# A two-layer convolution and attention kernel: the last conv's copies, PA's copies and the next image's statistics in another order

## The chip, the cores and the metric

The kernel runs on the eight cores of one Trainium2 chip. Each core computes two of the sixteen images by itself; the cores exchange nothing. The metric is the device time of the slowest core, in microseconds. Three runs of the kernel before gave a median of 904.98 us (904.19 to 907.15).

## The reference, cut to what matters

An image is 256 channels by 64 x 64 pixels (4096 columns). Both layers have the form x = x + L(gn(x)), where gn normalises groups of 8 channels by their mean and variance over all pixels.

```python
# layer 0: linear attention over the pixels
xn = rmsnorm(gn(x), g_norm)
q, k, v = split(W_qkv @ xn)
out = softmax_d(q) . (softmax_n(k) . v) * scale
x = x + rmsnorm(W_out @ out + b_out, g_out)
# layer 1: ReLU attention over 64 heads of 8 channels; 32 of them read the projection itself,
# 32 read it after a 5x5 depthwise conv and an 8x8 mix within the head
qkv = w_qkv @ gn(x)
agg = mix(depthwise5x5(qkv))
t = concat(qkv, agg); q, k, v = relu(t_q), relu(t_k), t_v
out = (q . (k^T v)) / (q . sum(k))
x = x + batchnorm(w_proj @ out)
```

## The kernel before, in words

The columns of an image are cut into 8 chunks of 512 (NC). Channels lie on the 128 partitions in two halves (KT). The order of the work is written out by hand, one program for each engine with semaphores between them: TensorE (PE), VectorE (DVE), ScalarE (ACT), GpSimd (POOL), and SyncE (SP), which issues every DMA. An engine works strictly through its own list, so an instruction that waits holds up all behind it.

For each image the program runs layer 0 (`chunk0` on PE and DVE, `normalise` on ACT, `prepare` on POOL) and then layer 1 in two pairs. A pair (`attend1` and `finish` on each engine) has these stages:

1. Projections of q, k and v (L1569). The results go to the tile QKV.
2. The direct turn (L1516, L1526), nine units, for the heads that read the projection itself.
3. The conv stretch. There are 12 convs (CONVS: four quads of k, v, q, so conv n is quad n // 3), each of 120 short matmuls (L1651). It runs over 28 slots, two for a conv: slot 2n is the first 80 matmuls and slot 2n+1 the last 40. `slot_steps(s)` lists the attention steps that every engine adds at slot s ahead of its conv work: "trans" (PE turns the evicted k and v, ACT and DVE copy them out), "kv", "sel" (selection: PE L1611 and L1612, DVE copies L1179 to L1185), "den" (denominators: PE L1636, ACT L902 and L904, which is a logarithm and an exponential, then POOL L703 multiplies), "p" (PE L1615, then DVE copies the quad's output weights to the tile PA, L1189 and L1191). For the last quad that copy is the step "keep" and the multiplications are DVE's "scale" (L1211).
   A conv reads the tile CT. SP gathers its high and low half (L559) by DMA, and DVE makes four copies shifted by a row group (`shifted_rows`, L1127), two of the high half (h = 0) and two of the low half (h = 1). DVE makes those of conv n+1 in slot 2n+1, on the two sides of the eviction OV of the v conv (L1220).
   From slot 22 on the steps "take", "q", "fd", "inv", "norm", "high", "low" and "direct" prepare the output of the first chunks.
4. The finish. For each of 8 chunks e, PE multiplies the gathered attention rows, split in a rounded part QAH (ACT, L933) and a rest QAL (DVE, L1241 and L1256), by PA (L1678). It also computes a denominator (L1483, chunks 4 to 7) and a direct part (L1499) two chunks ahead. DVE adds the sum to X (L1252). ACT inverts the denominators (`invert`, L787 and L789), DVE multiplies by them (`normal`, L1101), ACT and DVE split the product (`normal_high` L801, `normal_low` L1106), and ACT scales later q chunks (`relu_late`, L794). DVE's list opens with `normal` of chunk 3, and QAL of chunk 0 stands behind it.

In the last pair of image 0 (`last_pair`) the engines also begin image 1. SP loads its eight pieces of 512 KB into XN, where the projections have been read out (L464, one behind each of convs 2 to 9, RAW_SLOTS). DVE takes the statistics of one chunk behind each of convs 4 to 11 (`stats`, two instructions L1035, from STAT_SLOT = 4) and their moments behind the last (L1054 to L1058). At the head of the finish PE averages over the groups (`gavg`, L1403), DVE makes the variance (L1064 to L1066) and ACT the inverse root (`rstd`, L755 and L757), and DVE turns both to scale and offset at the third chunk (`affine_map`). ACT's squares (L832), POOL's sums of them (L644) and POOL's affine images (L604) of the first chunks stand among the chunks of that finish (AHEAD_ACT, AHEAD_POOL).

Of the two images and two pairs, three pairs have none of this last part. They are called ordinary here. Pair 1 of image 1 has the same stages as the last pair of image 0 and starts at 777.8 us against 339.0 us, so the two can be laid side by side.

## Time and profile before

| What | Value |
|---|---|
| Median of three runs | 904.98 us (904.19 to 907.15) |
| Profiled execution, whole | 905.59 us |
| Its span on the slowest core (core 7) | 903.3 us, so 2.3 us lie around it |
| Span of the eight cores | 894.4 to 903.3 us |
| Mean granted clock of TensorE, core 7 | 0.960 |
| PE busy, share of the span | 761.5 us, 84% |
| DVE busy | 675.1 us, 75% |
| ACT busy | 467.5 us, 52% |
| POOL busy | 277.0 us, 31% |

The stretches of rows 2 run from 339.00 to 449.50 us (last pair of image 0, direct turn to head of the finish), from 778.00 to 874.30 us (the same of an ordinary pair) and from 800.80 to 850.80 us (convs 2 to 10 of the latter).

The busy share is an average over stages with different limits. A timeline row reads: start, duration, engine, line, instruction, tiles, count, and in square brackets how long the engine stood idle just before and what ended that. The number behind an x is how many instructions the row merges.

### The profile page before, as it was taken

The page shows a single profiled execution, that of the slowest core. Times are in us where ns is not written, and L with a number is a line of the kernel's source. Part 1 is how long each engine was busy: PE and PEld are TensorE (multiplying, and loading weights), DVE is VectorE, ACT ScalarE, POOL GpSimd, SP SyncE. Part 2 cuts the span into 40 slices and gives each one's busy share as a digit, 9 for nine tenths or more (in the row PEclk, how much of TensorE's full clock was granted, in tenths as well). Part 3 has the DMA queues.
Part 4 walks back from the last instruction along what each step waited for, and adds up shares of the span by engine and source line. Part 5 has one row for each costly group of instructions (what it writes and reads, how often), then busy time and mean ns, then how long its engine had stood idle before and what let it go on. Part 6 is the DMA issues. An engine that isn't in the chain of part 4 may idle for free.

```text
span 903.3 us, 27131 instructions; the slowest of 8 cores (894.4 to 903.3 us)
## 1 busy us (share of the span) xinstructions
PE 761.5 (84%) x11810; PEld 445.5 (49%) x11810; DVE 675.1 (75%) x1080; ACT 467.5 (52%) x730; POOL 277.0 (31%) x303
## 2 busy tenths in 40 slices
PE   0588793998998999898788979589989899999986
PEld 0256442464545646444455754245644464655455
DVE  4899667767777756799686993876786785767776
ACT  0687593645347443133567846564443764422473
POOL 0769977300142000014237713680001500001420
PEclk9999796999999999999898997889999999999999
DMA  8142340026642022783137200002356200256516
GB/s 248 60 130 52 98 147 1 7 68 143 145 128 61 1 53 78 203 241 100 36 94 217 88 3 0 0 1 68 90 134 174 78 6 1 69 126 160 135 36 186
DMA packets 58181, 82.72 MB, mean 92 GB/s; under 512 B 6864, under 2 KB 35280, under 8 KB 57040
## 3 DMA queue, kind: packets, MB, share of 16 engines
q1 hardware_dynamic: 58064, 80.99, 33.5%
q8 instruction: 94, 1.54, 0.7%
q14 instruction: 23, 0.19, 0.1%
HBM read 31.06 MB, written 13.11 MB: 49 GB/s over the span
## 4 chain that ended last, share of the span: by engine, by line
PE 61%; DVE 22%; issue 7%; ACT 4%; DMA 2%; POOL 2%; SPq 1%; DVEq 0%; ACTq 0%; POOLq 0%
PE PS L1651 14%; PE PS L1569 12%; DVE CT L1127 6%; PE PS L1678 4%; PE PS L1516 4%; PE PS L1749 4%; PE PS L1499 3%; PE PS L1758 3%; PE PS L1483 2%; PE PS L1593 2%; PE PS L1442 2%; DVE ST L1035 2%; PE PS L1636 2%; PE PS L1526 2%; DMA XN<-in_x 1%
## 5 line engine op out<-in xcount | busy, mean ns | idle before, releaser
L1651 PE MATMUL PS<-CT,CW 64*32 64x512 f16 x5760 | 179.1, 380 | 19.4 <-issue 10.5
L703 POOL TENSOR_TENSOR OQ<-OQ,DN 128x512 f32<-128x512 f32 x24 | 32.5, 1354 | 416.9 <-ACT DN L904 416.9
L1127 DVE COPY CT<-CT 32x2176 f16<-32x2176 f16 x192 | 152.1, 792 | 8.7 <-DMA CT<-QKV 3.0
L1651 PEld LDWEIGHTS PS<-CT,CW 64*32 64x32 f16 x5760 | 80.7, 92 | 90.5 <-issue 35.6
L1569 PE MATMUL PS<-XN,W 128*128 128x512 f16 x528 | 115.3, 379 | 4.3 <-DVE QKV L1137 3.3
L1137 DVE SCALAR_TENSOR_TENSOR QKV<-PS,QKV 128x512 f16<-128x512 f32 x96 | 65.3, 690 | 48.7 <-ACT QKV L871 48.7
L871 ACT ACTIVATE QKV<-PS 128x512 f16<-128x512 f32 x96 | 56.9, 597 | 72.0 <-PE PS L1569 67.2
L1569 PEld LDWEIGHTS PS<-XN,W 128*128 128x128 f16 x528 | 51.0, 98 | 68.0 <-DVE QKV L1137 4.8
L1499 PE MATMUL PS<-QS_SPLIT,PD 128*128 128x512 f32 x192 | 56.9, 437 | 10.7 <-ACT QS_SPLIT L801 4.2
L897 ACT ACTIVATE KTb<-PS 128x512 f32<-128x512 f32 x32 | 19.1, 596 | 87.7 <-PE PS L1593 87.7
L597 POOL TENSOR_TENSOR CT<-QKV 128x512 f32<-128x512 f16 x32 | 41.3, 1306 | 64.9 <-DVE QS_SPLIT L1106 52.7
L1252 DVE SCALAR_TENSOR_TENSOR X<-PS,VEC,X 128x512 f32<-128x512 f32 x64 | 45.0, 744 | 11.5 <-PE PS L1678 11.5
L1442 PE MATMUL PS<-W,XN 128*128 128x128 f16 x768 | 47.6, 219 | 5.2 <-ACT VTb L728 5.2
L1442 PEld LDWEIGHTS PS<-W,XN 128*128 128x128 f16 x768 | 43.8, 98 | 14.1 <-ACT VTb L728 7.6
L1499 PEld LDWEIGHTS PS<-QS_SPLIT,PD 128*128 128x128 f32 x192 | 36.0, 193 | 29.1 <-issue 12.8
L1678 PE MATMUL PS<-QAH_SPLIT,PA 128*128 128x512 f32 x128 | 44.3, 428 | 6.5 <-DVE QAL_SPLIT L1241 6.5
L880 ACT ACTIVATE KTb<-PS,MX 124x512 f32<-124x512 f32 x36 | 24.7, 687 | 45.0 <-PE PS L1516 45.0
L1516 PE MATMUL PS<-I,QKV 128*124 128x128 f16 x576 | 40.1, 223 | 2.0 <-DVE QKV L1137 2.0
L1147 DVE TENSOR_SCALAR VTb<-PS,MX 124x512 f32<-124x512 f32 x36 | 27.0, 750 | 19.5 <-PE PS L1516 18.7
L644 POOL TENSOR_TENSOR QKV<-QKV 128x512 f32<-128x512 f32 x16 | 23.8, 1485 | 57.3 <-ACT QKV L832 56.3
L604 POOL TENSOR_SCALAR QKV<-XN,RS,NBI 128x512 f32<-128x512 f32 x32 | 38.8, 1219 | 0.0
L1516 PEld LDWEIGHTS PS<-I,QKV 128*124 128x124 f16 x576 | 35.6, 136 | 4.5 <-DVE QKV L1137 2.6
(180 smaller groups left out, 1505.0 us busy)
## 6 DMA issues: line engine op xcount, KB each, us to landing
CT<-QKV SPq DMA_DIRECT2D x192, 144.5 KB, 2.8
X<-in_x SPq DMA_DIRECT2D x4, 2048.0 KB, 12.2
QA<-OQ SPq DMA_DIRECT2D x64, 128.0 KB, 2.7
out_y<-X SPq DMA_DIRECT2D x16, 512.0 KB, 4.0
CW<-wc_split SPq DMA_DIRECT2D x48, 160.0 KB, 3.2
XN<-in_x SPq DMA_DIRECT2D x14, 512.0 KB, 5.7
WPA<-in_wpa SPq DMA_DIRECT2D x16, 128.0 KB, 3.2
wc_split<-CW SPq DMA_DIRECT2D x24, 80.0 KB, 1.8
```

The source lines that it names most:

```text
L597: pool.tensor_tensor(QF[:, c % QRING, :].rearrange("p (b w) -> p b w", w=W), padded(2, 0, HB8 * bh, HB8, t), padded(2, 1, HB8 * bh, HB8, t ...
L604: pool.tensor_scalar(buf[:, s, k, :], src(k, c), RS[:, k:k + 1], NBI[:, k:k + 1], ALU.mult, ALU.add).then_inc(signal, 1)
L871: act.activation(padded(ty, 0, HB8 * bh, HB8, t), PS[:, n % 4, :].rearrange("p (b w) -> p b w", w=W), ACT.Copy, scale=PROJ).then_inc(s_phi, 1)
L1127: V.tensor_copy(CT[to:to + 32, m, :, h, 0:NB * WP], CT[low:low + 32, m, :, h, WP:(NB + 1) * WP]).then_inc(s_cth, 1)
L1137: V.scalar_tensor_tensor(out=padded(ty, 1, HB8 * bh, HB8, t), in0=PS[:, n % 4, :].rearrange("p (b w) -> p b w", w=W), scalar=PROJ, in1=pad ...
L1252: V.scalar_tensor_tensor(out=xs, in0=PS[:, OBANK[d % 3] + k, :].rearrange("p (b w) -> p b w", w=W), scalar=VEC[:, 7, k:k + 1], in1=xs, op0 ...
L1442: last = MM_(PS[:, bank, j * P:(j + 1) * P], XN[:, d, b, k, j * P:(j + 1) * P], W0[:, a, k, o:o + HID], start=(i == 0), stop=(i == 3 * KT ...
L1499: last = MM_(PS[:, OBANK[d % 3] + k, :], PD[:, a, k * P:(k + 1) * P], QNS[:, b, d % 2, :], start=((a, b) == SPLIT[0]), stop=False)
L1516: last = MM_(PS[0:TP, DBANK[u % 2] + ty, j * P:(j + 1) * P], stretch(ty, a, 4 * u + j), I16[:, :], start=(a == 0), stop=(a == 1))
L1569: last = MM_(PS[:, n % 4, :].rearrange("p (c b w) -> p c b w", c=NC // 2, w=W), W1[:, a, k, ty, :], half_rows(b, k, bh, t), start=(i == 0) ...
L1651: last = MM_(PS[32 * g:32 * g + 32, 2 * m + R, :].rearrange("p (b w) -> p b w", w=W), CW[64 * R:64 * R + 64, n % CWR, g % 2, a, dx, :], mv ...
L1678: last = MM_(PS[:, OBANK[e % 3] + k, :], PA[:, a, k * P:(k + 1) * P], (QAH, QAL)[b][:, e % 2, :], start=False, stop=((a, b) == SPLIT[-1]))
```

## The change

It is one edit of constants and of the hand-written order, in these parts.

- The eight loads of image 1 go out earlier: four behind conv 1, then one behind each of convs 2 to 5 (RAW_SLOTS).
- DVE's statistics begin behind conv 1 (STAT_SLOT = 1) and end behind conv 8, and the moments stand right behind them. `gavg`, `variance` and `rstd` move from the finish to slot 20 (GN_SLOT), `affine_map` to slot 21; the averages use PSUM bank 4 instead of 7. PE waits for the variance at slot 23.
- ACT squares the first two chunks of image 1 in slot 21. Of its work for image 1, the finish keeps the squares of chunk 2 (at d = 5) and the first inverse root (at d = 7). POOL sums the squares in slots 21 and 24 and makes the affine images of chunks 0 and 1 in the finish.
- In every pair, DVE makes the two high copies of the last conv ahead of the selection of quad 2, and the two low ones ahead of OV's eviction.
- In every pair, "den" on ACT becomes a step "dln" of its own; for the second half of quad 2 it stands behind "trans" of the last quad. "keep" moves from slot 25 to slot 26, behind `normal` of chunk 2.
- In every pair, QAL of chunk 0 comes ahead of `normal` of chunk 3 on DVE, and `relu_late` of chunk 4 comes behind QAH of chunk 0 on ACT.

```diff
@@ -49,12 +49,12 @@
 AHEAD_DVE = 10
-AHEAD_POOL, AHEAD_ACT = (8, 9, 11), (4, 5, 7)
...
 SPLIT_W1 = 3
-RAW_SLOTS = (2, 3, 4, 5, 6, 7, 8, 9)
-STAT_SLOT = 4
+RAW_SLOTS = {1: (0, 1, 2, 3), 2: (4,), 3: (5,), 4: (6,), 5: (7,)}
+STAT_SLOT = 1
+GN_SLOT = 20
 DIRECT_COPIES = {1: (0, 0), 2: (0, 1), 3: (0, 2), 4: (0, 3), 5: (1, 0), 6: (1, 1), 7: (1, 2), 8: (1, 3)}
@@ -393,17 +393,17 @@
                 steps += {5: [("trans", q, 0)], 6: [("trans", q, 1)], 8: [("kv", q, 0), ("kv", q, 1)], sel: [("sel", q, 0)],
-                          den0: [("den", q, 0), ("p", q, 0)], den1: [("den", q, 1)]}.get(s - 2 * TY * q, [])
+                          den0: [("den", q, 0), ("dln", q, 0), ("p", q, 0)], den1: [("den", q, 1), ("dln", q, 1)]}.get(s - 2 * TY * q, [])
             steps += {2: [("dkv", 0, DU - 2), ("dturn", 0, 0)], 3: [("dkv", 0, DU - 1)], 4: [("turn", 0, 0)],
...
                       -1: [("fd", 0, 0), ("inv", 0, 0), ("trans", last, 0), ("norm", 0, 0), ("q", 0, 2), ("den", last - 1, 1),
-                           ("trans", last, 1), ("fd", 0, 1), ("inv", 0, 1), ("kv", last, 0), ("kv", last, 1), ("high", 0, 0)],
+                           ("trans", last, 1), ("dln", last - 1, 1), ("fd", 0, 1), ("inv", 0, 1), ("kv", last, 0), ("kv", last, 1), ("high", 0, 0)],
                       0: [("norm", 0, 1), ("sel", last, 0), ("fd", 0, 2), ("high", 0, 1), ("low", 0, 0)],
-                      1: [("den", last, 0), ("den", last, 1), ("p", last, 0), ("low", 0, 1), ("q", 0, 3), ("scale", last, 0),
-                          ("scale", last, 1), ("keep", last, 0)],
-                      2: [("direct", 0, 0), ("inv", 0, 2), ("norm", 0, 2)],
+                      1: [("den", last, 0), ("den", last, 1), ("dln", last, 0), ("dln", last, 1), ("p", last, 0), ("low", 0, 1), ("q", 0, 3), ("scale", last, 0),
+                          ("scale", last, 1)],
+                      2: [("direct", 0, 0), ("inv", 0, 2), ("norm", 0, 2), ("keep", last, 0)],
                       3: [("direct", 0, 1), ("fd", 0, 3), ("high", 0, 2), ("low", 0, 2)]}.get(s - 2 * CONVS, [])
@@ -566,9 +566,9 @@
                         if n in RAW_SLOTS and last_pair(img, pair):
-                            if n == RAW_SLOTS[0]:
-                                sp.wait_ge(s_pj, (pp + 1) * TY * NC + 1)
-                            raw(img + 1, RAW_SLOTS.index(n) // KT, RAW_SLOTS.index(n) % KT)
+                            sp.wait_ge(s_pj, (pp + 1) * TY * NC + 1)
+                            for piece in RAW_SLOTS[n]:
+                                raw(img + 1, piece // KT, piece % KT)
                     output_weights(pp, pair, QUADS - 1)
@@ -626,6 +626,13 @@
                 pool.tensor_tensor(XN[:, c, 1, :, :], HBA[:, c % NH, :, :], XN[:, c, 0, :, :], ALU.subtract).then_inc(s_lo, 1)
+
+            def squares_sum(img, c):
+
+                pool.wait_ge(s_sq, img * 2 * NC + 2 * (c + 2) + 2)
+                if c >= 0:
+                    pool.wait_ge(s_ss, img * NC + c + 1)
+                pool.tensor_tensor(SQSA[:, c % 2, :], SQA[:, c % 2, 0, :], SQA[:, c % 2, 1, :], ALU.add).then_inc(s_sqs, 1)
@@ -638,10 +645,7 @@
                 if c + 2 < NC:
-                    pool.wait_ge(s_sq, img * 2 * NC + 2 * (c + 2) + 2)
-                    if c >= 0:
-                        pool.wait_ge(s_ss, img * NC + c + 1)
-                    pool.tensor_tensor(SQSA[:, c % 2, :], SQA[:, c % 2, 0, :], SQA[:, c % 2, 1, :], ALU.add).then_inc(s_sqs, 1)
+                    squares_sum(img, c)
                 if img == 0 and c >= PREP:
@@ -696,6 +700,10 @@
                     for s in range(SLOTS):
+                        if last_pair(img, pair) and s == 2 * CONVS - 3:
+                            squares_sum(img + 1, -2)
+                        if last_pair(img, pair) and s == 2 * CONVS:
+                            squares_sum(img + 1, -1)
                         for what, q, h in slot_steps(s):
@@ -711,8 +719,10 @@
                             take_q(pp, c + 1)
-                        if last_pair(img, pair) and c in AHEAD_POOL:
-                            prepare(img + 1, AHEAD_POOL.index(c) - 2)
+                        if last_pair(img, pair) and c == NC:
+                            affine(HBA, 0, 0, s_h, lambda k, c: RAW[:, c, k, :])
+                        if last_pair(img, pair) and c == NC + 3:
+                            prepare(img + 1, 0)
@@ -826,11 +836,15 @@
                 if c + 2 < NC:
-                    if c + 2 >= 2:
-                        act.wait_ge(s_sqs, img * NC + c + 1)
-                    for k in range(KT):
-                        act.activation(SQA[:, c % 2, k, :], RAW[:, c + 2, k, :], ACT.Square, scale=RS[:, k:k + 1],
-                                       bias=NBI[:, k:k + 1]).then_inc(s_sq, 1)
+                    squares(img, c)
+
+            def squares(img, c):
+
+                if c + 2 >= 2:
+                    act.wait_ge(s_sqs, img * NC + c + 1)
+                for k in range(KT):
+                    act.activation(SQA[:, c % 2, k, :], RAW[:, c + 2, k, :], ACT.Square, scale=RS[:, k:k + 1],
+                                   bias=NBI[:, k:k + 1]).then_inc(s_sq, 1)
@@ -885,6 +899,12 @@
                         n = s // 2
+                        if last_pair(img, pair) and s == GN_SLOT:
+                            rstd(img * 2 + 3)
+                        if last_pair(img, pair) and s == GN_SLOT + 1:
+                            act.wait_ge(s_gn, img * 2 + 3)
+                            for c in (-2, -1):
+                                normalise(img + 1, c)
                         if pair == 0 and s < KT * NC:
@@ -895,7 +915,7 @@
                                 act.activation(KTb[:, h, :, :].rearrange("p j m -> p (j m)"), PS[:, 4, :], ACT.Copy).then_inc(s_ak, 1)
-                            if what == "den":
+                            if what == "dln":
                                 act.wait_ge(s_den, i + 1)
@@ -921,9 +941,6 @@
-                    if last_pair(img, pair):
-                        rstd(img * 2 + 3)
-                    relu_late(pp, 4)
                     for d in range(NC):
@@ -932,6 +949,7 @@
                         if d == 0:
+                            relu_late(pp, 4)
                             invert(pp, 3)
@@ -941,10 +959,10 @@
                             relu_late(pp, 5)
-                        if d in AHEAD_ACT and last_pair(img, pair):
-                            if d == AHEAD_ACT[0]:
-                                act.wait_ge(s_gn, img * 2 + 3)
-                            normalise(img + 1, AHEAD_ACT.index(d) - 2)
+                        if d == 5 and last_pair(img, pair):
+                            squares(img + 1, 0)
+                        if d == 7 and last_pair(img, pair):
+                            rms(INVA, 0, img + 1, TBANK, s_ss, s_ln, s_inv, s_xn, 1, L_XS0)
...
@@ -1159,6 +1177,14 @@
                     n = s // 2
+                    final = s == 2 * CONVS - 3
+                    if last_pair(img, pair) and s == GN_SLOT:
+                        variance(img * 2 + 3, 4)
+                    if last_pair(img, pair) and s == GN_SLOT + 1:
+                        affine_map(img * 2 + 3, 1.0)
+                    if final:
+                        for low in (32, 64):
+                            shifted_rows(pp, n + 1, 0, low)
                     for what, q, h in slot_steps(s):
@@ -1211,7 +1237,7 @@
                         for low in (32, 64):
-                            shifted_rows(pp, n + 1, 0, low)
+                            shifted_rows(pp, n + 1, final, low)
                     if s % 2 == 1 and n < CONVS and n % TY == 1:
@@ -1219,7 +1245,7 @@
                                         SCA[:, 0:1], None, ALU.mult).then_inc(s_ev[1], 1)
-                    if s % 2 == 1 and 2 <= n + 1 < CONVS:
+                    if s % 2 == 1 and 2 <= n + 1 < CONVS and not final:
                         for low in (32, 64):
@@ -1228,17 +1254,15 @@
                             stats(e, of_raw)
-                        if e == NC:
+                        if e == NC - 1:
                             moments(img * 2 + 3)
...
-                if last:
-                    variance(img * 2 + 3)
-                normal(pp, 3)
                 dve.wait_ge(s_fah, pp * NC + 1)
                 V.tensor_tensor(QAL[:, 0, :], attended(0), QAH[:, 0, :].bitcast(F32), ALU.subtract).then_inc(s_fal0, 1)
+                normal(pp, 3)
                 for c in range(2, NC + 3):
@@ -1261,8 +1285,6 @@
                         normal(pp, c + 1)
-                    if last and c == 3:
-                        affine_map(img * 2 + 3, 1.0)
...
@@ -1578,6 +1600,11 @@
                     n, ch = s // 2, s % 2
+                    if last_pair(img, pair) and s == GN_SLOT:
+                        pe.wait_ge(s_ak, pp * 2 * QUADS + 2 * QUADS - 2)
+                        gavg(img * 2 + 3, 4)
+                    if last_pair(img, pair) and s == 2 * CONVS - 1:
+                        pe.wait_ge(s_gvar, img * 2 + 3)
                     for what, q, h in slot_steps(s):
@@ -1657,10 +1684,6 @@
                 pp = img * PAIRS + pair
-                if last_pair(img, pair):
-                    pe.wait_ge(s_dln, (pp + 1) * 2 * QUADS)
-                    gavg(img * 2 + 3)
-                    pe.wait_ge(s_gvar, img * 2 + 3)
                 direct(pp, 2)
...
```

DVE's list around the selection of quad 2, in the last pair of image 0. L1127 of before is L1145 of after, L1035 is L1053, L1179 to L1185 (selection) are L1205 to L1211, L1220 (OV) is L1246. Before:

```order
L1127 COPY CT<-CT 32x2x1088 x4
L1035 BN_STATS ST<-XN 128x6 x2
L1173 TENSOR_TENSOR KVM<-PS,CO 128x64
L1175 COPY KS<-PS 128x2
L1179 COPY KVM<-PS 128x32
L1180 COPY KS<-PS 128x2
L1185 TENSOR_SCALAR DM<-CO,KS 128x128 x2
L1127 COPY CT<-CT 32x2x1088 x2
L1220 TENSOR_SCALAR OV<-PS,SCA 128x1024
L1127 COPY CT<-CT 32x2x1088 x2
L1035 BN_STATS ST<-XN 128x6 x2
L1189 CAST PA<-PS 32x256
```

After, the same place:

```order
L1145 COPY CT<-CT 32x2x1088 x4
L1082 COPY G<-PS 128x4
L1083 TENSOR_TENSOR G<-G 128x2
L1084 TENSOR_TENSOR G<-G 128x2
L1199 TENSOR_TENSOR KVM<-PS,CO 128x64
L1201 COPY KS<-PS 128x2
L1089 TENSOR_SCALAR RS<-RS 128x2
L1090 SCALAR_TENSOR_TENSOR NBI<-G,RS 128x2
L1145 COPY CT<-CT 32x2x1088 x2
L1205 COPY KVM<-PS 128x32
L1206 COPY KS<-PS 128x2
L1211 TENSOR_SCALAR DM<-CO,KS 128x128 x2
```

The statistics are gone from here, five small instructions of the variance and the affine map have come, and two of the copies stand ahead of the selection. Behind the last row shown come the two low copies, OV's eviction and PA's copies.

DVE's list at the end of the last quad and the head of the finish, same pair. QAL is L1241 before and L1264 after. Before:

```order
L1211 TENSOR_TENSOR OQ<-OQ,DN 128x512 x2
L1189 CAST PA<-PS 32x256
L1191 TENSOR_TENSOR PA<-PS,PA 32x256
L1054 BN_AGGR MV<-ST 128x2
L1055 BN_AGGR MV<-ST 128x2
L1056 COPY G<-MV 128x2
L1057 TENSOR_TENSOR G<-MV 128x2
L1058 TENSOR_TENSOR G<-MV,G 128x2
L1101 TENSOR_TENSOR CT<-CT,PS 128x512
L1106 TENSOR_TENSOR QS_SPLIT<-CT,QS_SPLIT 128x512
L1064 COPY G<-PS 128x4
L1065 TENSOR_TENSOR G<-G 128x2
```

After:

```order
L1237 TENSOR_TENSOR OQ<-OQ,DN 128x512 x2
L1119 TENSOR_TENSOR CT<-CT,PS 128x512
L1215 CAST PA<-PS 32x256
L1217 TENSOR_TENSOR PA<-PS,PA 32x256
L1124 TENSOR_TENSOR QS_SPLIT<-CT,QS_SPLIT 128x512
L1264 TENSOR_TENSOR QAL_SPLIT<-QA,QAH_SPLIT 128x512
L1119 TENSOR_TENSOR CT<-CT,PS 128x512
L1280 TENSOR_TENSOR QAL_SPLIT<-QA,QAH_SPLIT 128x512
```

The moments and the variance have left, `normal` of chunk 2 stands ahead of PA's copies, and QAL of chunk 0 stands ahead of `normal` of chunk 3.

SP's list at the start of the conv stretch of that pair (loads L464, gathers L559, conv weights L533). Before:

```order
L559 DMA CT<-QKV 64x1x1156 x4
L533 DMA CW<-wc_split 128x640
L559 DMA CT<-QKV 64x1x1156 x4
L533 DMA CW<-wc_split 128x640
L464 DMA XN<-in_x 128x2x512
L559 DMA CT<-QKV 64x1x1156 x4
```

After:

```order
L559 DMA CT<-QKV 64x1x1156 x4
L533 DMA CW<-wc_split 128x640
L464 DMA XN<-in_x 128x2x512 x4
L559 DMA CT<-QKV 64x1x1156 x4
L533 DMA CW<-wc_split 128x640
L464 DMA XN<-in_x 128x2x512
```

Four loads, 2048 KB together, now stand ahead of the gather for conv 2.

## Rows read from the trace of the kernel before

**Rows 1.** The chain that ended last, by engine (share of the span).

```profile
PE 61%; DVE 22%; issue 7%; ACT 4%; DMA 2%; POOL 2%; SPq 1%; DVEq 0%; ACTq 0%; POOLq 0%
```

**Rows 2.** Stretches: length, busy PE, PEld, DVE, ACT, POOL, granted clock, DMA share, GB/s.

```profile
339.00:449.50 110.50, 93.79 (x2289) 53.33 (x2287) 88.72 (x146) 40.69 (x62) 17.06 (x13) 0.97 0.49 134
778.00:874.30 96.30, 88.98 (x2287) 51.76 (x2285) 73.67 (x122) 40.36 (x60) 17.24 (x13) 1.00 0.45 110
800.80:850.80 50.00, 48.32 (x1366) 26.10 (x1366) 39.85 (x70) 15.07 (x20) 5.77 (x5) 1.00 0.66 159
```

**Rows 3.** Timeline of DVE, last pair: first and last statistics, moments, first scale.

```profile
382.98 1.29 DVE L1035 BATCH_NORM_STATS2 ST<-XN 128x6 f32<-128x512 f32 x2
...
432.53 1.28 DVE L1035 BATCH_NORM_STATS2 ST<-XN 128x6 f32<-128x512 f32 x2
...
437.57 2.08 DVE L1211 TENSOR_TENSOR OQ<-OQ,DN 128x512 f32<-128x512 f32 x2
...
440.61 0.37 DVE L1054 BATCH_NORM_AGGREGATE MV<-ST 128x2 f32<-128x48 f32 x1
...
441.64 0.16 DVE L1058 TENSOR_TENSOR G<-MV,G 128x2 f32<-128x2 f32 x1
```

**Rows 4.** Timeline of DVE, ordinary pair, around the selection of quad 2.

```profile
842.35 2.96 DVE L1127 COPY CT<-CT 32x2176 f16<-32x2176 f16 x4
...
849.13 0.19 DVE L1179 COPY KVM<-PS 128x32 f32<-128x32 f32 x1 [2.74 <-PE PS L1612]
...
849.93 2.20 DVE L1127 COPY CT<-CT 32x2176 f16<-32x2176 f16 x2
...
853.49 2.88 DVE L1127 COPY CT<-CT 32x2176 f16<-32x2176 f16 x2
```

**Rows 5.** Timeline of ACT, ordinary pair: eviction of the last conv.

```profile
862.06 1.11 ACT L921 ACTIVATE OQ<-PS,SCA 128x1024 f32<-128x1024 f32 x1
```

**Rows 6.** Timelines of DVE, ACT and PE, ordinary pair: scale and head of the finish.

```profile
865.85 2.04 DVE L1211 TENSOR_TENSOR OQ<-OQ,DN 128x512 f32<-128x512 f32 x2
...
871.02 0.63 ACT L933 ACTIVATE QAH_SPLIT<-QA 128x512 fp32r<-128x512 f32 x1 [0.21 <-DMA QA<-OQ]
...
874.28 0.70 PE L1678 MATMUL PS<-QAH_SPLIT,PA 128*128 128x512 f32 x2 [1.63 <-DVE QAL_SPLIT L1241]
...
875.97 1.41 DVE L1252 SCALAR_TENSOR_TENSOR X<-PS,VEC,X 128x512 f32<-128x512 f32 x2 [0.63 <-PE PS L1678]
...
878.41 0.69 DVE L1101 TENSOR_TENSOR CT<-CT,PS 128x512 f32<-128x512 f32 x1 [0.43 <-ACT PS L789]
...
895.93 0.40 PE L1678 MATMUL PS<-QAL_SPLIT,PA 128*128 128x512 f32 x1
```

**Rows 7.** Timeline of PE: start of the direct turn and of conv 5, in both pairs.

```profile
339.05 1.07 PE L1516 MATMUL PS<-I,QKV 128*124 128x128 f16 x16
...
380.57 2.40 PE L1651 MATMUL PS<-CT,CW 64*32 64x512 f16 x80
...
777.82 1.07 PE L1516 MATMUL PS<-I,QKV 128*124 128x128 f16 x16
...
817.28 2.38 PE L1651 MATMUL PS<-CT,CW 64*32 64x512 f16 x80
```

**Rows 8.** Timelines of PE and DVE, last pair, finish.

```profile
449.56 0.76 PE L1678 MATMUL PS<-QAH_SPLIT,PA 128*128 128x512 f32 x1 [1.59 <-DVE QAL_SPLIT L1241]
...
454.93 0.69 DVE L1101 TENSOR_TENSOR CT<-CT,PS 128x512 f32<-128x512 f32 x1 [0.43 <-ACT PS L789]
...
467.11 1.63 PE L1499 MATMUL PS<-QS_SPLIT,PD 128*128 128x512 f32 x6 [1.38 <-issue]
...
472.29 2.37 PE L1499 MATMUL PS<-QS_SPLIT,PD 128*128 128x512 f32 x6 [2.15 <-issue]
...
479.67 0.40 PE L1678 MATMUL PS<-QAL_SPLIT,PA 128*128 128x512 f32 x1
```

**Rows 9.** DMA issues of the page: tiles, count, KB each, us to landing.

```profile
X<-in_x SPq DMA_DIRECT2D x4, 2048.0 KB, 12.2
```

16 lines of the change are left out of this document (8 added, 8 removed).

## The prediction, made before the changed kernel was run

> **What bounds the kernel now.** I read the chain that ended last first: PE holds 61% of it and DVE 22% [rows 1]. So PE is the bound in most stages and DVE in some, and the question is in which. The change touches the last pair of image 0 most, so I laid that pair beside the same pair of image 1. The table of stretches gives 110.5 us against 96.3 us from the direct turn to the head of the finish [rows 2]. PE is busy 94 us in the one and 89 in the other, at granted clocks of 0.97 and 1.00. DVE is busy 88.7 us against 73.7. The 15 us more on DVE answer to the 14.2 us more in length.
>
> The timelines show where these 14 us arise. Take the start of the direct turn as zero in both pairs (339.05 and 777.82 us, 438.77 apart [rows 7]). Conv 5 starts at 380.57 against 817.28 [rows 7], so it is 2.06 us late before any statistics have run: the first ones are at 382.98 [rows 3], and four loads had gone out by then. DVE's scale comes at 437.57 [rows 3] against 865.85 [rows 6], 10.5 us late. The first product with PA comes at 449.56 [rows 8] against 874.28 [rows 6], 14.05 us late. The last product ends at 480.07 [rows 8] against 896.33 [rows 6], 22.5 us late. The last pair thus pays 2.1 us in the first convs, 8.4 in the later ones, 3.6 between scale and first product, and 8.5 in the finish.
>
> **The four ordinary edits (every pair).** *Copies of the last conv.* DVE waits 2.74 us for the selection of quad 2, and then makes the two high copies in 2.20 us [rows 4]. Moved ahead, they fit in that wait (four undisturbed copies take 2.96 us, so two take 1.5). The low copies then take the place of the high ones, OV is evicted at the same time as now, and the 2.88 us behind it go. PA's copies and the next VTb copy can come up to 2.9 us earlier. What is late next is ACT. Its logarithm and exponential for quad 2 now stand behind the last quad's k copy, on the way to the eviction of the last conv at 862.06 us [rows 5]. An action on a tile of this size takes 0.63 us (QAH [rows 6]), so these two are 1.3 us more on that way, against what DVE gives PE by turning earlier. The two come out about even, since PE's turn then waits for ACT's first k copy and not for VTb. I take 0 for this edit, with ends at 1.3 us lost (both actions in full on the path) and 2.9 us gained (all that leaves DVE's list).
>
> *The head of the finish.* QAH of chunk 0 starts at 871.02 and takes 0.63 us, yet the first product comes at 874.28 [rows 6], because DVE sits in `normal` of chunk 3 until ACT has inverted. With QAL first, the product can start at 871.65 + 0.69 + 0.1, about 872.45: 1.8 us earlier. How much of that lives to the end? DVE's idle time before its first update of X is 0.63 us, and in the steady stretch it waits 0.43 us for ACT's inverse [rows 6]. ACT and DVE hand each other the later chunks, and `relu_late` of 0.7 us now stands ahead of the inverse of chunk 3. So DVE gains only its 0.63 us and PE soon waits for it again. I take 0.7 us a pair, with ends at 0 (the relu eats it) and 1.8 (PE alone binds). The 0.7 is near the row of 0.63. Moving "keep" behind `normal` of chunk 2 starts that chunk's split 0.7 us earlier, and PA is still ready before the first product. It adds nothing of its own.
>
> Three ordinary pairs give 3 x 0.7 = 2.1 us.
>
> **The last pair.** *Statistics.* Eight times two instructions, 1.29 us a time [rows 3], are 10.3 us; moments (440.61 to 441.80), variance and affine map, the last two taken at the length of the first together, add 2.4. These 12.7 us now fall between convs 1 and 10. In an ordinary pair DVE is busy 39.85 of those 50 us [rows 2], so it has 10.15 us of waits there, 2.74 of them just before the selection [rows 4]. If every wait could be filled, 12.7 + 1.5 (the high copies) - 10.15 = 4.0 us would be left. But waits for PE in the middle cannot all be filled, because PE itself is busy 48.3 of the 50 us and falls behind whenever DVE does. The other end is what the same work costs now, 8.4 us for 10.3. I take 4.8 us, nearer the lower end, because the statistics of convs 1 to 3 fall where DVE waits most and the critical steps of convs 9 to 11 get free of them. To this the 2.06 us of the loads stay, since four of them still go out behind convs 2 to 5. The scale is then 6.9 us late and not 10.5: 3.6 us gained (range -1.5 to 6.5).
>
> *The burst of four loads.* They are 2048 KB, allowed once the projections have ended (339 us), and the gather for conv 2 stands behind them. A load of 2048 KB takes 12.2 us to land [rows 9], so it ends near 352 us, about when conv 0 starts, and that gather goes out later still. I cost it at nothing. If that cover fails, each us of overhang is a us for conv 2.
>
> *The averages.* Between scale and norm of chunk 4 the last pair takes 454.93 - 437.57 = 17.36 us [rows 3, 8] and an ordinary one 878.41 - 865.85 = 12.56 us [rows 6]. Without moments, variance and root on that path, and with the 0.65 us from above, it is 11.9 us: 5.45 us gained. Their new place costs DVE what was counted above; ACT, busy 15 of 50 us in that stretch [rows 2], has room for the root and for four squares of some 0.7 us, and PE's wait for the variance at slot 23 is over before it comes.
>
> *The finish.* From the norm of chunk 4 to the last product the last pair takes 25.1 us and an ordinary one 17.9 [rows 6, 8]. Of the 7.2 us more, PE's stalls before two direct parts are 1.38 and 2.15 us [rows 8]; both stand behind ACT's squares of chunks 0 and 1. One group of squares stays at d = 5, so I keep the second stall and drop the first, with 0.7 us by which the lower clock lengthens the products behind it (six direct ones take 2.37 us after the second stall and 1.63 after the first [rows 8]), and 0.6 us of DVE's time: 2.7 us gained (1.4 to 4). POOL's squares for chunk 2 come earlier in the next stage, which I put at 0.4 us (0 to 1).
>
> **Port.** One low copy beside POOL's take costs 1.46 us against 0.74 alone: 2.20 us for two against 2.96 for four [rows 4]. In the last pair POOL's sum of squares (some 1.2 us, the mean of POOL's instructions in rows 2) now also runs in slot 21, where DVE makes copies. The Trainium skill ("SBUF — State Buffer", Who interferes with whom) says that VectorE and GpSimd share a port pair under an exclusive lock, and that the second comer blocks for the whole instruction. By that rule up to two more copies would each wait there, and an estimate is 1.4 us less gain. The trace agrees on the single copies.
>
> **The sum.** 2.1 + 3.6 + 5.45 + 2.7 + 0.4 = 14.25 us. The profiled execution took 905.59 us, so 891.3. It lies 0.6 us above the median of 904.98, which gives 890.7; I predict 891 us.
>
> **The rivals.**
>
> *A. DVE's backlog fills its waits.* The statistics cost only the 4.0 us and the loads' 2.06 us disappear behind DVE, and PE keeps more of its 1.8 us in each pair (1.3 instead of 0.7, four times). That is 2.9 + 2.4 = 5.3 us more: 886. For it speaks PE's full clock in the ordinary pair; against it, that the delay in the first convs comes ahead of DVE's. Chance 0.18.
>
> *B. The statistics cost as much in their new place.* DVE is already what PE waits for around convs 2 and 3, and a further 5 us are not filled anywhere. The 3.6 us are not gained, and POOL takes a us of the finish back: 895.5. For it speaks that the 8 instructions pairs now stand in a stretch with DVE 80% busy; against it, that 8.4 us were paid even with the last four in the most critical place. Chance 0.22.
>
> *C. The burst blocks DVE's list (slower).* The statistics behind conv 1 wait in DVE's list for the first two pieces, and the copies of conv 3 stand behind them. If four loads at once and the gathers of conv 2 hold each other up, DVE stands at slot 3 and PE behind it. The price is one us for each us that the pieces land after about 360 us; it decides from 14 us, so landing at 376, 36 us after issue. A load of 2048 KB lands after 12.2 us [rows 9], which speaks strongly against. At 40 us after issue the time is 908. Chance 0.05.
>
> *D. The root chain moves the wait instead of removing it.* ACT waits for the variance at slot 20 and for the affine map at slot 21, ahead of the denominators of quads 1 and 2, and the gather of quad 1 and the last eviction wait for these. If DVE reaches slot 20 some 14 us behind PE, all is given back: 905, no change. DVE's 12.7 us make that far. Chance 0.03.
>
> The forecast has 0.52. Its own range is 888 to 895. With A and B the range for 8 in 10 is 885 to 897. Differences under 0.3% (2.7 us) can't be told from no change. Faster: 0.52 + 0.18 + 0.22 less a little for their tails, 0.91; same 0.04; slower 0.05.
>
> **What would show it.** In the trace of the changed kernel: the first product with PA about 1.4 us behind the start of QAH's first action and not 3.3; the first X update about 0.5 us earlier against the scale; conv 5 of the last pair 1 to 3 us late against image 1's, and its scale about 7 us late; scale to first product within 1 us of an ordinary pair; one stall of about 2 us before the direct part of chunk 7 and none before that of chunk 6; the last conv's eviction at its old distance from conv 10. The forecast is wrong if the last pair's scale is still 10 us late, if DVE's idle time ends on a load at slot 3, or if the ordinary pairs differ by more than 1.5 us each.

## The result, and the profile after

The changed kernel takes 897.64 us (median of 20 runs), beside 906.17 us for the kernel before in 20 runs of the same session. The ratio is 0.9911, with a 95% interval of 0.9887 to 0.9936. The forecast was 891.0 us with a range of 885 to 897. The gain lies clear of no change and has the forecast's sign, but it is 8.1 us by the ratio (8.5 between the medians) where 14.25 were expected.

The first view is the list of cores of the profiled execution of after.

```profile
core 0: 890.4 us, clock 0.968
core 1: 893.0 us, clock 0.963
core 2: 906.6 us, clock 0.937
core 3: 905.0 us, clock 0.938
core 4: 887.0 us, clock 0.974
core 5: 892.4 us, clock 0.970
core 6: 891.5 us, clock 0.966
core 7: 889.1 us, clock 0.970
```

Cores 2 and 3 had a lower clock early on, so for after the rows of the ordinary pairs, of the first layer and of the whole span are means over the other six cores; all other entries, and all of before, are means over eight. "Last pair" is pair 1 of image 0. "Turn" is the start of the direct turn, "scale" that of the last quad's scale on DVE, and "end" the end of the last product with PA. Means in us:

| Stretch | before | after | forecast | found |
|---|---|---|---|---|
| Three ordinary pairs, turn to end | 119.8, 119.7, 119.3 | 118.3, 118.6, 117.9 | -2.1 | -4.0 |
| Last pair: turn to first conv matmul | 11.9 | 15.1 | 0 | +3.2 |
| first conv matmul to scale | 84.0 | 85.5 | -3.6 | +1.5 |
| scale to norm of chunk 4 | 16.6 | 12.0 | -5.45 | -4.6 |
| norm of chunk 4 to end | 24.5 | 20.8 | -2.7 | -3.7 |
| Image 1's first layer (end to next turn) | 145.6 | 145.1 | -0.4 | -0.5 |
| Whole span | 898.6 | 890.6 | -14.25 | -8.1 |

The last pair gives about 3.7 us where 11.75 were forecast. Both of its first two rows went the wrong way.

**The turn.** PE in the direct turn of after, cores 7 and 1 (start, duration, line, count, idle time before):

```profile
343.17 0.38 PE L1548 MATMUL PS<-VTb,KTb 124*32 124x33 f32 x20
344.98 0.32 PE L1548 MATMUL PS<-VTb,KTb 124*32 124x33 f32 x12 [1.43 <-issue]
```
```profile
345.21 0.38 PE L1548 MATMUL PS<-VTb,KTb 124*32 124x33 f32 x20
349.21 0.44 PE L1548 MATMUL PS<-VTb,KTb 124*32 124x33 f32 x12 [3.62 <-issue]
```

A group of 32 matmuls waits for its operands once, at its head. Here PE stops after the 20th, for 1.43 and 3.62 us, and "issue" means that no semaphore ended it. All eight cores have such a stop of 1.4 to 3.6 us at this matmul, and before has none there. The busy share of the DMA engines in 40 slices of the window 337 to 353 us, core 1 of after:

```profile
DMA  7989961016958966889999999985200000100000
```

A slice is 0.4 us. The engines are nearly full until 347.8 us and idle from 348.6 us on, and PE goes on at 349.21. In before (core 7, slices of 0.7 us from 337 us) they are idle in most of that stage, except for a single packet now and then:

```profile
DMA  9898500000000000000000000796446699978788
```

Those single packets (23 GB/s in a slice) are of a queue of their own, that of instructions, with 16 KB each (packets, MB, share of 16 engines; a page of before and after alike):

```profile
q8 instruction: 94, 1.54, 0.7%
```

In before PE and PEld run 23,620 instructions and this queue has 94 packets, so a packet goes with some 250 instructions of TensorE. The trace has each packet's time. On core 1 of after, one starts at 346.71 us, in the midst of the burst, and has landed at 347.70; PE goes on 1.5 us later. The same on all cores (first packet of this queue in the turn of the last pair, us behind the turn):

| Kernel | packet starts | PE's stop |
|---|---|---|
| before | 3.7 to 4.5 | none above 0.4 us in the turn |
| after | 6.3 to 8.4 | 1.4 to 3.6 us, ends 1.3 to 1.5 us behind the packet's landing |
| before with the burst alone (see the first experiment) | 6.5 to 9.0 | 1.4 to 4.1 us, ends 1.3 to 1.5 us behind the landing |
| loads one by one (a later experiment) | 3.7 to 5.0 | none above 0.4 us in the turn |

PE is through the 20th matmul some 7.3 us behind the turn. A packet takes about 1 us and PE goes on 1.3 to 1.5 us behind its landing, so one that starts at 4.5 us comes in time and one that starts at 6.3 does not. The packet starts late where the loads fill the DMA engines.

Before has stops of the same sort in its convs, where its own loads run. This one stands right ahead of conv 5, on core 7, and again ends 1.5 us behind a packet's landing (377.32 us):

```profile
378.86 1.27 PE L1651 MATMUL PS<-CT,CW 64*32 64x512 f16 x34 [1.36 <-issue]
```

**The convs.** Between 359.5 and 424.8 us the chain of waits on core 7 runs mostly through DVE. DVE there, conv 1 to conv 4:

```profile
362.35 1.47 DVE L1145 COPY CT<-CT 32x2176 f16<-32x2176 f16 x2
363.85 1.29 DVE L1053 BATCH_NORM_STATS2 ST<-XN 128x6 f32<-128x512 f32 x2
...
366.12 0.42 DVE L1224 CAST PD<-PS 128x256 fp32r<-128x256 f32 x1 [0.19 <-PE PS L1653]
...
370.03 1.29 DVE L1053 BATCH_NORM_STATS2 ST<-XN 128x6 f32<-128x512 f32 x2
371.23 0.67 DVE L1194 COPY VTb<-PS 128x512 f32<-128x512 f32 x1
371.94 2.96 DVE L1145 COPY CT<-CT 32x2176 f16<-32x2176 f16 x4
374.93 1.29 DVE L1053 BATCH_NORM_STATS2 ST<-XN 128x6 f32<-128x512 f32 x2
...
379.21 1.28 DVE L1246 TENSOR_SCALAR OV<-PS,SCA 128x1024 f32<-128x1024 f32 x1 [1.30 <-PE PS L1678]
```

The same instructions in before, where no statistics stand among them:

```profile
366.54 0.69 DVE L1168 COPY VTb<-PS 128x512 f32<-128x512 f32 x1 [1.47 <-PE PS L1593]
...
376.45 1.47 DVE L1127 COPY CT<-CT 32x2176 f16<-32x2176 f16 x2 [1.12 <-DMA CT<-QKV]
380.17 1.28 DVE L1220 TENSOR_SCALAR OV<-PS,SCA 128x1024 f32<-128x1024 f32 x1 [2.24 <-PE PS L1651]
```

With one more of 0.31 us, before waits 5.1 us here and after 1.5. The 3.9 us of three chunks' statistics thus took the place of 3.6 us of waits: these three were nearly free. Later, around the selection of quad 2 (DVE, then ACT, then POOL):

```profile
415.42 0.16 DVE L1084 TENSOR_TENSOR G<-G 128x2 f32<-128x2 f32 x1
...
418.37 2.11 DVE L1211 TENSOR_SCALAR DM<-CO,KS 128x128 f32<-128x128 f32 x2
420.51 2.97 DVE L1145 COPY CT<-CT 32x2176 f16<-32x2176 f16 x2
```
```profile
415.62 0.29 ACT L765 ACTIVATE RS<-G,CO 128x2 f32<-128x2 f32 x1 [4.36 <-DVE G L1084]
...
416.05 0.67 ACT L922 ACTIVATE DN<-PS,CO 128x512 f32<-128x512 f32 x1
```
```profile
417.46 1.71 POOL L711 TENSOR_TENSOR OQ<-OQ,DN 128x512 f32<-128x512 f32 x1 [10.20 <-ACT DN L924]
419.12 1.27 POOL L635 TENSOR_TENSOR QKV<-QKV 128x512 f32<-128x512 f32 x1
420.35 2.54 POOL L597 TENSOR_TENSOR CT<-QKV 128x512 f32<-128x512 f16 x2
```

ACT waits 4.36 us for the variance (3.5 to 5.2 over the cores) and only then makes the logarithm of quad 1's denominators. POOL's product thus falls beside DVE's selection, and its sum of squares (L635) right behind it. DM takes 2.11 us there; in before it took 0.48 us with no instruction of POOL beside it. The two low copies take 2.97 us, which is no news: in before they took 2.88 us, beside POOL as well.

**The finish.** First product and first chunks of an ordinary pair (pair 1 of image 1), ACT, PE and DVE, which answer to [rows 6]:

```profile
857.66 0.63 ACT L950 ACTIVATE QAH_SPLIT<-QA 128x512 fp32r<-128x512 f32 x1 [1.39 <-DMA QA<-OQ]
858.20 0.71 ACT L804 ACTIVATE CT<-CT,MX 128x512 f32<-128x512 f32 x1
858.82 0.64 ACT L797 ACTIVATE PS<-PS,CO 128x512 f32<-128x512 f32 x1
859.49 0.58 ACT L799 ACTIVATE PS<-PS 128x512 f32<-128x512 f32 x1
```
```profile
859.17 0.71 PE L1701 MATMUL PS<-QAH_SPLIT,PA 128*128 128x512 f32 x2 [0.17 <-DVE QAL_SPLIT L1264]
```
```profile
860.10 0.69 DVE L1119 TENSOR_TENSOR CT<-CT,PS 128x512 f32<-128x512 f32 x1 [1.08 <-ACT PS L799]
```

The first product comes 1.51 us behind QAH's start, not 3.26. But DVE now waits 1.08 us for the inverse of chunk 3, since ACT makes `relu_late` (L804) ahead of it.

### The profile page after: what moved, and what is told of

Same layout as the page of the kernel before. It is cut to its first block, busy times and chain, and to the rows that moved or that the text cites. A ratio compares the mean times of both kernels' runs of the same rounds, so it can differ in the third digit from the quotient of the medians.

```text
span 906.6 us, 27130 instructions; the slowest of 8 cores (887.0 to 906.6 us)
## 1 busy us (share of the span) xinstructions
PE 778.9 (86%) x11810; PEld 449.5 (50%) x11810; DVE 670.3 (74%) x1080; ACT 467.4 (52%) x730; POOL 269.9 (30%) x303
## 4 chain that ended last, share of the span: by engine, by line
PE 62%; DVE 20%; issue 7%; ACT 7%; DMA 2%; SPq 1%; POOL 0%; DVEq 0%; ACTq 0%; POOLq 0%
PE PS L1678 15%; PE PS L1591 13%; PE PS L1701 4%; DVE CT L1145 4%; PE PS L1538 4%; PE PS L1772 4%; PE PS L1521 3%; PE PS L1781 3%; PE PS L1620 2%; PE PS L1663 2%; PE PS L1505 2%; DVE ST L1053 2%; PE PS L1548 2%; PE PS L1464 2%; DVE QKV L1356 1%
## 5 line engine op out<-in xcount | busy, mean ns | idle before, releaser
L1678 PE MATMUL PS<-CT,CW 64*32 64x512 f16 x5760 | 184.2, 392 | 13.8 <-DVE CT L1145 7.1
L1145 DVE COPY CT<-CT 32x2176 f16<-32x2176 f16 x192 | 148.0, 771 | 10.3 <-DMA CT<-QKV 4.5
L1591 PE MATMUL PS<-XN,W 128*128 128x512 f16 x528 | 120.8, 392 | 3.2 <-DVE QKV L1155 2.5
L885 ACT ACTIVATE QKV<-PS 128x512 f16<-128x512 f32 x96 | 56.9, 598 | 76.9 <-PE PS L1591 71.7
L917 ACT ACTIVATE KTb<-PS 128x512 f32<-128x512 f32 x32 | 19.0, 595 | 90.8 <-PE PS L1620 90.7
L1521 PE MATMUL PS<-QS_SPLIT,PD 128*128 128x512 f32 x192 | 52.2, 410 | 6.5 <-DVE QS_SPLIT L1124 4.0
L597 POOL TENSOR_TENSOR CT<-QKV 128x512 f32<-128x512 f16 x32 | 38.0, 1204 | 46.8 <-DVE QS_SPLIT L1124 38.7
L1521 PEld LDWEIGHTS PS<-QS_SPLIT,PD 128*128 128x128 f32 x192 | 34.3, 188 | 27.7 <-issue 21.3
L1538 PE MATMUL PS<-I,QKV 128*124 128x128 f16 x576 | 42.7, 231 | 1.9 <-DVE QKV L1155 1.9
L1701 PE MATMUL PS<-QAH_SPLIT,PA 128*128 128x512 f32 x128 | 41.6, 406 | 1.1 <-DVE QAL_SPLIT L1264 1.1
L1538 PEld LDWEIGHTS PS<-I,QKV 128*124 128x124 f16 x576 | 38.1, 143 | 4.5 <-DVE QKV L1155 2.4
L635 POOL TENSOR_TENSOR QKV<-QKV 128x512 f32<-128x512 f32 x16 | 22.8, 1422 | 56.1 <-ACT QKV L846 35.3
L1663 PE MATMUL PS<-OQ,DM 128*128 128x512 f32 x64 | 35.3, 644 | 2.4 <-ACT OQ L941 1.5
## 6 DMA issues: line engine op xcount, KB each, us to landing
X<-in_x SPq DMA_DIRECT2D x4, 2048.0 KB, 11.4
```

Of the source, the lines that this page charges most:

```text
L597: pool.tensor_tensor(QF[:, c % QRING, :].rearrange("p (b w) -> p b w", w=W), padded(2, 0, HB8 * bh, HB8, t), padded(2, 1, HB8 * bh, HB8, t ...
L885: act.activation(padded(ty, 0, HB8 * bh, HB8, t), PS[:, n % 4, :].rearrange("p (b w) -> p b w", w=W), ACT.Copy, scale=PROJ).then_inc(s_phi, 1)
L1145: V.tensor_copy(CT[to:to + 32, m, :, h, 0:NB * WP], CT[low:low + 32, m, :, h, WP:(NB + 1) * WP]).then_inc(s_cth, 1)
L1521: last = MM_(PS[:, OBANK[d % 3] + k, :], PD[:, a, k * P:(k + 1) * P], QNS[:, b, d % 2, :], start=((a, b) == SPLIT[0]), stop=False)
L1538: last = MM_(PS[0:TP, DBANK[u % 2] + ty, j * P:(j + 1) * P], stretch(ty, a, 4 * u + j), I16[:, :], start=(a == 0), stop=(a == 1))
L1591: last = MM_(PS[:, n % 4, :].rearrange("p (c b w) -> p c b w", c=NC // 2, w=W), W1[:, a, k, ty, :], half_rows(b, k, bh, t), start=(i == 0) ...
```

## The experiments

Unless said otherwise landmarks are again means over the eight cores, and "turn", "conv part" and "head" are the stretches turn to first conv matmul, first conv matmul to scale, and scale to norm of chunk 4. Two profiles of the same kernel give the size of chance: in the last pair, after had 15.1 and 15.2 us for the turn and 85.5 and 85.5 for the conv part. The kernels of the old order whose edits lie outside the conv part had 84.0, 85.4 and 86.3 there, so one of 84.0 may be a low draw. The conv part also gets shorter where the turn gets longer: from conv 0 to conv 2 it is 11.2 to 11.4 us behind a turn of 12 us and 10.3 to 11.2 behind one of 14.5 to 16. Stretches cut at the starts of conv 5 and conv 8, in the section on early statistics, are free of that.

### The burst alone

```diff
 # the kernel before
-RAW_SLOTS = (2, 3, 4, 5, 6, 7, 8, 9)
+RAW_SLOTS = {1: (0, 1, 2, 3), 2: (4,), 3: (5,), 4: (6,), 5: (7,)}
```

> The kernel before with one edit: the eight loads of image 1 leave as in the changed kernel, four of them at conv 1 and one each at convs 2 to 5. Theory 1 (the burst delays what TensorE's sequencer fetches): the stretch of the last pair of image 0 from the first transpose of its turn to its first conv matmul grows from 11.7-12.2 us to about 15 us (13.3-16.9) as in the changed kernel, with one stop of TensorE of 1.4 to 3.6 us in the middle of a group of matmuls of the direct turn that no semaphore ends; everything behind it as before, so the pair takes about 3 us more and the kernel 908-910 us. Rival (the loss belongs to the statistics, to ScalarE's or VectorE's new order): the stretch stays at 11.7-12.2 us and the kernel at about 906 us.

Turn 16.1 us (13.3 to 17.9), conv part 82.7, end at 140.5 us where before has 137.1. PE on core 4:

```profile
346.39 0.39 PE L1526 MATMUL PS<-VTb,KTb 124*32 124x33 f32 x20
350.85 0.43 PE L1526 MATMUL PS<-VTb,KTb 124*32 124x33 f32 x12 [4.08 <-issue]
```

The loss comes with the loads alone, at the same matmul, and the first instruction packet of the turn starts 6.5 to 9.0 us behind it and not 3.7 to 4.5. Theory 1 holds. The kernel's time, 906.6 us in its one run, would have suited the rival; it is the stretch that tells.

### Statistics left out, in both orders

```diff
-                            stats(e, of_raw)
+                            dve.sem_inc(s_bn, KT)
```

> The changed kernel without the 24 bn_stats of image 1 (left out; its means are then meaningless, all else runs). Theory 2 (VectorE is the bound of the last pair from conv 2 to the last selection, so the statistics cost nearly their own time there): the stretch from the first conv matmul to the last pair's scale falls from 85.5 us to about 77-79 us, which is what other pairs take. Rival (they lie in waits of VectorE): it falls by under 2 us.

> The kernel before without the 24 bn_stats of image 1 (left out; its means are then meaningless). Theory 2: the stretch from first conv matmul to scale falls from 84.0 us to the same 77-79 us as in the changed kernel without them, so the statistics cost the same 5-7 us wherever they stand. Rival (the new place is cheaper, as the prediction had it, and the loss came with the copies or the averages): here the fall is above 6 us and in the changed kernel 3 us less.

(Both kernels leave out the statistics of image 1. The traces count 16 such instructions, not the 24 of these texts.) After: conv part 85.5 to 80.0 us, turn to scale 100.6 to 96.1. Before: 84.0 to 80.4, and 95.9 to 92.3. The 10.9 us of statistics cost 4.5 us from turn to scale in the new place and 3.7 in the old, or up to 6.0 going by the highest of the old orders. Their removal does not show the new place to be cheaper. That both conv parts would fall to 77 to 79 us is refuted: some 3 us above an ordinary pair's 77.2 have another cause. Of these, about 2 us are stops of PE with no semaphore, 3.4 to 4.2 us in the conv part of these two kernels against 1.7 to 2.7 in their ordinary pairs of image 1.

### Early statistics, old averages

```diff
 # the kernel before, with the burst
-STAT_SLOT = 4
+STAT_SLOT = 1
```

> The kernel before with the loads of image 1 as in the changed one and its bn_stats three convs earlier (from conv 1), averages, squares and finish left where they were. With the burst alone the stretch from first conv matmul to scale took 82.7 us, in the changed kernel 85.5. Theory 2 (a bn_stats costs about as much at conv 1 to 3 as at conv 9 to 11, since VectorE is late from conv 1 on): 82.5 to 84 us here, and the rest of the 85.5 is the averages', squares' and GpSimd's work at conv 10 and 11. Rival (the early place is dearer, the averages cost nothing): 85 to 86 us. Rival of the prediction (the early place hides 3.6 us): 80 us or less.

Turn 14.5 us, conv part 83.2. By the conv part the early place costs what the late one did (82.7 with the burst alone). Cut finer, it does not (means over the eight cores, us):

| Kernel | turn to conv 5 | conv 5 to conv 8 | conv 8 to scale |
|---|---|---|---|
| Ordinary pair, before | 39.9 | 16.3 | 32.9 |
| Before | 41.2 | 18.3 | 36.4 |
| Before without statistics | 41.3 | 16.9 | 34.0 |
| Burst alone | 44.1 | 18.5 | 36.1 |
| Burst and early statistics | 44.2 | 18.8 | 34.7 |
| After | 44.5 | 18.6 | 37.5 |
| After without statistics | 44.7 | 16.4 | 35.0 |

The first column holds the burst's 3 us, still in full at conv 5 (five kernels with the old loads have 41.2 to 41.9 there), and nothing of the early statistics: 44.1 without and 44.2 with them, and in after 44.7 and 44.5. In the middle both orders pay some 2 us for them. In the last column, four chunks' statistics less at convs 8 to 11 bring 1.4 us (36.1 to 34.7). After then loses 2.8 us in this column (34.7 to 37.5), with the averages, the squares and the rest of the change. So the early place is cheaper, and what the change sets beside it at slots 20 and 21 takes back more than it gave. From conv 5 to the scale after has 56.1 us in both of its profiles, before 54.8, and two more kernels with before's conv stretch 56.0 and 56.4.

### The averages' surroundings

```diff
 # the changed kernel: ScalarE, GpSimd
-                        if last_pair(img, pair) and s == GN_SLOT:
-                            rstd(img * 2 + 3)
                         if last_pair(img, pair) and s == GN_SLOT + 1:
+                            rstd(img * 2 + 3)
...
-                        if last_pair(img, pair) and s == 2 * CONVS - 3:
-                            squares_sum(img + 1, -2)
                         if last_pair(img, pair) and s == 2 * CONVS:
+                            squares_sum(img + 1, -2)
                             squares_sum(img + 1, -1)
```

> The changed kernel with two orders altered in the last pair of image 0: ScalarE's rstd of image 1 stands behind dln(1,1) (slot 21 in place of 20), and both sums of squares on GpSimd stand at slot 24 (the first was at slot 21). Theory 3 (rstd waits 4.4 us for VectorE and keeps dln, and with it GpSimd's OQ product, back until it lies beside VectorE's selection of quad 2, whose DM takes 2.11 us in place of 0.48 and low copies 2.97 in place of 2.20): these are back at 0.5 and 2.2 us, and the stretch from first conv matmul to scale falls from 85.5 to about 83 us. Rival (DM's and the copies' length is set by something else, such as their own order or the DMA): the lengths stay and the stretch moves by under 0.5 us.

Conv part 86.0 us: no gain, so theory 3 falls. The rows show why (DVE and POOL, core 7):

```profile
416.28 3.95 DVE L1143 COPY CT<-CT 32x2176 f16<-32x2176 f16 x4
...
423.59 1.66 DVE L1209 TENSOR_SCALAR DM<-CO,KS 128x128 f32<-128x128 f32 x2
425.28 1.47 DVE L1143 COPY CT<-CT 32x2176 f16<-32x2176 f16 x2
```
```profile
418.34 1.30 POOL L710 TENSOR_TENSOR OQ<-OQ,DN 128x512 f32<-128x512 f32 x1 [5.11 <-ACT DN L922]
...
422.98 2.19 POOL L597 TENSOR_TENSOR CT<-QKV 128x512 f32<-128x512 f16 x2 [3.34 <-PE PS L1676]
```

The low copies are back at 1.47 us. But POOL's product now lies beside the four copies ahead (3.95 us for 2.96), and POOL's take beside DM, which has 1.66 us and not the 0.5 of theory 3. The overlap with POOL moved instead of going.

### Averages two slots later

```diff
 # the changed kernel, with the sums of squares at slot 24
-GN_SLOT = 20
+GN_SLOT = 22
```

> The changed kernel with only these two things moved: averages of image 1 at slot 22, both sums of squares at slot 24 (loads in the burst, ReLU as changed). Same two outcomes as above, by themselves: first conv matmul to scale 83 us (the averages' place cost 2.3 us) or 85.5 to 88 us (they cost as much or more nearer to the last selection).

Conv part 90.0 us, 4.5 more, and more than either outcome. ACT stands 12.9 us for the variance and POOL 8.1 us behind PE (waits of core 7, 395 to 450 us: total, times, longest):

```profile
ACT RS L764 <- DVE G L1083: 12.9, 1, 12.9
POOL CT L597 <- PE PS L1677: 8.1, 1, 8.1
```

The place of the averages and the sums moves the conv part by 4.5 us; slot 20 is better than 22.

### Loads two by two, and one by one

```diff
 # the changed kernel
-RAW_SLOTS = {1: (0, 1, 2, 3), 2: (4,), 3: (5,), 4: (6,), 5: (7,)}
+RAW_SLOTS = {1: (0, 1), 2: (2, 3), 3: (4, 5), 4: (6, 7)}
 # and in the other kernel
+RAW_SLOTS = {1: (0,), 2: (1,), 3: (2,), 4: (3,), 5: (4,), 6: (5,), 7: (6,), 8: (7,)}
-STAT_SLOT = 1
+STAT_SLOT = 2
```

> The changed kernel with its eight loads of image 1 two by two, at convs 1, 2, 3 and 4 (in place of four, one, one, one, one). Theory 1 (the delay goes with the amount in flight at once): the turn-to-first-conv stretch of the last pair falls from a mean of 15.1 us to 12-13 us, and the kernel by 2 to 3 us against the changed one. Rival (any load that lies there stops the fetch, since the second load of each pair is issued right behind the first): the stop only shrinks a little or falls later, and the stretch stays above 14 us or a new stop of the same sort stands in conv 0 or 1.

Turn 13.1 us, as expected, but the conv part is 87.8 and turn to scale 100.8 us. The chain of waits on core 7 (start, us, what) has the stops again, later:

```profile
344.84 0.60 issue
...
361.84 2.55 issue
...
379.71 1.62 issue
```

In sum nothing is gained; the rival was right.

> The changed kernel with image 1's eight loads one by one at convs 1 to 8 and the bn_stats one conv later (from conv 2), averages still at slot 20. Theory 1 (single loads leave gaps for TensorE's instructions, bursts don't): turn to first conv matmul 11.9-12.2 us on every core, PE's idle time without a semaphore (turn to scale, TensorE alone) 4 us as in the kernel before instead of 6.3, stretch from first conv to scale 84 to 86 us, end of the pair about 130 us instead of 133.4. Rival (each load costs its part wherever it is, as two by two did: 100.8 us from turn to scale against 100.6): turn to scale stays at 100 to 101 us.

Turn 11.9 us on average (11.7 to 12.3), and PE's idle time without a semaphore 3.7 us instead of 6.3: so far as expected. But conv 8 to scale grew from 37.5 to 42.2 us, turn to scale is 102.7 us, more than theory and rival had, and the end came at 135.4 us. Core 7 (PE, then DVE):

```profile
427.23 0.56 PE L1425 MATMUL PS<-G,CO 128*128 128x4 f32 x2 [6.90 <-DVE G L1076]
```
```profile
424.45 1.29 DVE L1053 BATCH_NORM_STATS2 ST<-XN 128x6 f32<-128x512 f32 x2
...
426.92 0.16 DVE L1076 TENSOR_TENSOR G<-MV,G 128x2 f32<-128x2 f32 x1
```

With the statistics one conv later the moments come right ahead of slot 20, and PE stands 6.90 us at the average (6.1 to 7.0 over the cores, and 0 to 1.4 in the changed kernel). This is the prediction's rival D, seen on PE. The same loads and statistics with the ReLU of chunk 4 back in front (a section below) have turn 11.9 us again, conv 8 to scale 42.1 and the end at 134.3, 0.9 us behind the changed kernel though the ReLU alone gives 0.6 us. There 4.5 to 5.5 us less than the changed kernel had been expected, and the stretches refute it. Its ratio to before, 0.984 (0.979 to 0.990), overlaps with the changed kernel's and does not decide it.

### Loads spread, slack kept

```diff
 # the changed kernel, with the ReLU of the section below
+RAW_SLOTS = {1: (0, 1), 2: (2,), 3: (3,), 4: (4,), 5: (5,), 6: (6,), 7: (7,)}
```

> The changed kernel with the ReLU of chunk 4 back in front, and the loads of image 1 two at conv 1 and one each at convs 2 to 7, bn_stats from conv 1 as in the changed kernel, so that moments stay a conv ahead of their average. In the kernel with single loads and bn_stats from conv 2 the turn was undisturbed (11.9 us) but conv 8 to scale grew from 37.5 to 42.0 us. If that growth came from the chain of the averages, now without slack, then here: turn to first conv 12 to 13 us, conv 8 to scale 37.5 us, turn to scale 97.5 to 99 us (changed kernel 100.6), end of the pair 130 to 131 us, kernel about 892 us. If the growth came from late loads instead: conv 8 to scale above 40 us again. If two loads cost as two by two did: turn to scale 100.5 us.

Turn 12.6 us, conv part 86.5, conv 8 to scale 37.5, turn to scale 99.1, end 131.3 (133.2 with the burst and that ReLU). So the growth above was the lost slack of one conv between moments and average, not late loads, and 1.9 us of the burst's loss come off. Times of the whole kernel are too scattered to tell (ratio 0.988, 0.977 to 0.9996).

> The same with the averages of image 1 two slots later (slot 22, at conv 11) and both sums of squares on GpSimd at slot 24. Early bn_stats alone gave 83.2 us from first conv matmul to scale, all of the change 85.5: if the averages, rstd and squares in slots 20 and 21 are the 2.3 us between them, the stretch falls to about 83 us and the pair ends 1 to 2 us earlier than in the kernel with slot 20. If the averages then stand right ahead of the last selection and delay it: scale 1 to 3 us later than with slot 20.

Conv part 90.8 us: slot 22 costs 4.3 us here too.

### The head of the finish

```diff
 # the kernel before: VectorE; in the second kernel ScalarE too
-                normal(pp, 3)
                 dve.wait_ge(s_fah, pp * NC + 1)
                 V.tensor_tensor(QAL[:, 0, :], attended(0), QAH[:, 0, :].bitcast(F32), ALU.subtract).then_inc(s_fal0, 1)
+                normal(pp, 3)
...
-                    relu_late(pp, 4)
                     for d in range(NC):
...
                         if d == 0:
+                            relu_late(pp, 4)
                             invert(pp, 3)
```

> The kernel before with QAL's first low part ahead of the norm of chunk 3 on VectorE, nothing else. Theory 4 (the gain of an ordinary pair comes from the start of the finish, where this is the first link): in pairs 0, 2 and 3 the stretch from the scale of the last quad to the norm of chunk 4 goes from 12.6 to 11.9 us, what stands ahead of it (first conv matmul to scale, 76.3-77.4) and behind it (17.9) stays. Rival (the gain comes from keep and the low copies of the last conv): this kernel's ordinary pairs are as before within 0.2 us, and the copies-only kernel shows the fall.

> The kernel before with QAL first on VectorE and, on ScalarE, the late ReLU of chunk 4 behind QAH's first copy. Theory 4: ScalarE's 0.6 us goes out of the way of QAH as well, the stretch from scale to the norm of chunk 4 takes 11.9 us and the first matmul of PA comes 1.5 to 2 us earlier (8.5 to 6.7 us behind scale). Rival (ReLU order doesn't count, VectorE is the first link): as with QAL alone within 0.2 us.

> The changed kernel with the late ReLU of chunk 4 back in front of QAH's first copy on ScalarE. From QAL first alone (scale to norm of chunk 4: 11.3 us, first PA matmul 6.9 us behind scale) and QAL first with the moved ReLU (11.9 and 6.9 us): this move alone costs 0.6 us a pair, because the norm of chunk 4 on VectorE is the later one and waits for that ReLU. Theory: ordinary pairs go from 11.9 to 11.3 us, the last pair of image 0 likewise, the kernel by 2 to 2.5 us. Rival (ScalarE is the first link of the finish here, since keep was moved too): 11.9 us stays.

Head in the three ordinary pairs: before 12.6 us, QAL first 11.3, QAL and ReLU 11.9, changed kernel 11.9, changed kernel with the ReLU in front again 11.2 to 11.3. (With QAL first alone 11.9 had been expected.) The stretch behind it is 17.7 in all four, 17.9 before. QAL first is thus worth 1.5 us a pair, and the ReLU's new place takes 0.6 us of it back in every pair. With the ReLU in front, the first product still comes 1.5 us behind QAH, and the inverse of chunk 3 comes 0.6 us earlier (changed kernel with the ReLU in front, ACT and DVE):

```profile
855.40 0.63 ACT L951 ACTIVATE QAH_SPLIT<-QA 128x512 fp32r<-128x512 f32 x1 [0.80 <-DMA QA<-OQ]
855.93 0.64 ACT L797 ACTIVATE PS<-PS,CO 128x512 f32<-128x512 f32 x1
```
```profile
857.22 0.69 DVE L1119 TENSOR_TENSOR CT<-CT,PS 128x512 f32<-128x512 f32 x1 [0.47 <-ACT PS L799]
```

DVE's wait is 0.47 us and no longer 1.08.

### Copies alone, dln alone

```diff
 # the kernel before, step order of VectorE at slot 21
+                    if final:
+                        for low in (32, 64):
+                            shifted_rows(pp, n + 1, 0, low)
...
-                            shifted_rows(pp, n + 1, 0, low)
+                            shifted_rows(pp, n + 1, final, low)
...
-                    if s % 2 == 1 and 2 <= n + 1 < CONVS:
+                    if s % 2 == 1 and 2 <= n + 1 < CONVS and not final:
 # the changed kernel, ScalarE at slot 23
-                           ("trans", last, 1), ("dln", last - 1, 1),
+                           ("dln", last - 1, 1), ("trans", last, 1),
```

> The kernel before with the copies for the last conv alone moved: the high ones ahead of quad 2's selection, the low ones ahead of OV. The prediction had this at 0 (-1.3 to +2.9 us a pair). Theory: conv 11 starts a little earlier but the selection of quad 2 is later by as much: first conv matmul to scale stays at 76.3-77.4 us within 0.3 in ordinary pairs and at 84.0 within 1 us in the last pair. Rival (selection is what ends last): +0.5 to +1.5 us in that stretch of each pair, 2 to 6 us on the kernel.

> The changed kernel with ScalarE's dln(2,1) again ahead of the wait for the second transpose of the last quad (as before), the rest of the change kept. If the dln's new place has a part in the ordinary pairs' gain: their first conv matmul to scale is 0.3 to 0.5 us longer than 77.2 (mean of the pairs but the last of image 0). If it counts for nothing: 77.2 within 0.3 us; the last pair 85.5 within 1 us either way.

Copies: conv parts of the ordinary pairs 77.0, 76.8, 76.3 (before 77.4, 77.4, 76.8; the burst-only kernel, the same there, 77.4, 76.8, 76.3), last pair 84.3. The dln: 76.7, 76.9, 76.2 against 77.1, 77.2, 76.4 of the changed kernel's first profile (six cores) and 77.4, 77.3, 76.9 of its second. These differences are small beside chance. The last stretch tells more, as it hardly differs from core to core. Medians over the cores in the three ordinary pairs, us:

| Kernel | conv 10 to conv 11 | conv 11 to scale |
|---|---|---|
| Before | 6.7, 7.0, 6.5 | 13.56, 13.57, 13.56 |
| Copies moved alone | 6.2, 6.6, 6.1 | 13.20, 13.20, 13.20 |
| Changed | 6.4, 6.5, 6.0 | 13.81, 13.82, 13.82 |
| Changed, dln as before | 6.0, 6.3, 6.3 | 13.20, 13.21, 13.20 |

The copies bring 0.36 us behind the start of conv 11 and about 0.4 ahead of it, some 0.7 us together. The dln's new place costs 0.6 us in every pair (in the last pair of image 0 this stretch goes from 15.48 to 14.87 without it). The changed kernel's PE there waits for ACT's eviction of the last conv, and with dln as before it does not (core 7, pair 1 of image 1):

```profile
849.97 1.98 PE L1663 MATMUL PS<-OQ,DM 128*128 128x512 f32 x4 [0.38 <-ACT OQ L941]
```

### All together, beside the changed kernel

> The changed kernel with three edits: loads of image 1 two at conv 1 and one each at convs 2 to 7; the ReLU of chunk 4 in front of QAH's first copy; ScalarE's dln(2,1) ahead of the wait for the second transpose of the last quad. From the landmarks of the runs that had them: 2.1 us in the last pair of image 0 (133.4 to 131.3, ReLU among them), 0.6 us in each of the other three pairs from the ReLU, and up to 0.5 us in each pair from dln. Together 4 to 6 us under the changed kernel, timed beside it in the same call; if dln's 0.5 us is chance (cores differ by that much), 4 us.

> The changed kernel as it is, timed beside the one with the three edits. Every theory expects the ratio to the kernel before of the result, 0.991 (0.989 to 0.994), and the last pair's stretch from turn to first conv matmul at 13.3 to 17 us again.

The kernel with the three edits: ratio 0.9844 to the kernel before (0.978 to 0.991); the changed kernel, timed beside it, 0.9880 (0.9815 to 0.9945). The lowest times are 891.13 and 898.90 us (before 907.14). The intervals overlap, so the times alone don't settle it. The landmarks are sharper: the four pairs end at 118.3, 130.5, 117.9 and 117.4 us, against 119.3, 133.5, 118.8 and 118.2, in sum 5.7 us less, of which 4 to 6 were expected. The dln's part is not chance: conv 11 to scale has 13.20 us here too. The changed kernel's turn was 15.2 us again (13.0 to 17.1).

## Why the prediction was wrong, point by point

- **The burst of four loads, cost at nothing: the first step that failed.** It named conv 2's gather as all that stands behind the loads. The 2 MB fell into the direct turn, and what stood behind them were PE's own instruction packets. It costs 3.2 us in the turn, and still some 3 us at conv 5. The experiment with the burst alone shows the cost, the packets' times (start 6.3 to 8.4 us behind the turn for 3.7 to 4.5) show what PE waited for, and single loads take both away. How packets and loads share the DMA engines is not shown. The prediction's 2.06 us "of the loads" had the same sort of stop in it (1.36 us just ahead of conv 5), put down there to the loads and not followed up.
- **The statistics, 3.6 us gained: nothing was. The second step that failed is the cost of the averages in their new place,** taken as DVE's own time, with "room" on ACT. The early statistics themselves did what was forecast: those of convs 1 to 3 filled waits and cost nothing up to conv 5, and convs 8 to 11 got 1.4 us shorter without them. But the averages are a chain over PE, DVE, ACT and DVE. ACT stood 4.36 us before the variance with quad 1's logarithm behind it, and from conv 8 to the scale after needs 2.8 us more than early statistics alone. The dln has 0.6 us of it; how the rest divides between averages, squares and POOL's sums was not taken apart. On core 7 the scale came 12.0 us later than image 1's, where 7 was forecast and 10 named as the refutation. Rival B's outcome came true (nothing gained), by another mechanism: it had the statistics cost as much in the new place.
- **Port.** The estimate by the Trainium skill ("SBUF — State Buffer", Who interferes with whom) was 1.4 us less gain, from the sum of squares beside copies. The trace bears the mechanism out: beside POOL, DM took 2.11 us for 0.48. But it was DM that was met, by the sum of squares and by POOL's product, which ACT's wait for the variance had delayed; the copies hardly changed. Moving both gave nothing back (86.0 against 85.5 us), so what the lock costs here at the end stays open; it is under what one profile tells.
- **The averages, 5.45 us:** right for core 7, from which it was read: it went from 17.4 to 11.9 us. The mean over the cores went by 4.6, from 16.6 to 12.0.
- **The finish, 2.7 us:** the named stall stayed and the other went. The size was 3.7 us on average and 4.3 on core 7; the stall that stayed took 1.47 us (before one direct part of L1521) and not the 2.15 that the sum kept.
- **The head of the finish, 0.7 us a pair:** measured -0.7 to the norm of chunk 4 and another -0.3 behind it. This is a sum of two which the prediction named as ends: 1.5 us of gain by QAL, and 0.6 us "the relu eats". With 0.3 us less in the conv part an ordinary pair gave 1.3 us: 4.0 and not 2.1 in three.
- **Copies for the last conv, 0:** right, and in its two terms: 0.7 us gained by the copies, 0.6 lost by ACT's logarithm and exponential on the way to the last eviction. Both are smaller than the ends of 2.9 and 1.3.
- **The baseline.** All terms of the last pair were read on core 7, whose last pair took 141.0 us where the mean was 137.1. That looks like chance, as all cores do the same work: in after it took 132.9 with a mean of 133.4. From conv 5 to the scale core 7 was 8.4 us behind an ordinary pair, and the mean only 5.6, so there was less to gain than the forecast had. Read on core 7 alone the pair gave 8.1 us. A forecast for the slowest core has to take the mean of the cores for its terms.
- **Rival D**, at 0.03, was closer than its chance: a single conv of slack separates the changed kernel from it.

## What to carry to other kernels

A transfer has no cost "behind other work" until its stage has been looked at for everything else that needs the DMA engines, the instructions of the engine that sets the pace among them; spreading it must not use up the slack of what waits for its data. Single instructions of one engine can fill its waits, as the early statistics did; a chain over several engines put into a full stretch costs more than its instructions' time, for each engine stops what stands behind its link. Look at each link's wait and at what it holds up. An edit that moves two things at once can hide a loss in a gain, so try each alone, and compare stretches short enough that chance elsewhere is left out.

## What the runs showed of the hardware

- PE stood still 1.4 to 4.1 us in the midst of a group of matmuls, with no semaphore, while four loads of 512 KB ran. On all cores it went on 1.3 to 1.5 us behind the landing of a 16 KB packet of the instruction queue, which had started 2 to 5 us later than without the loads. On core 7 of the kernel with two loads at a time such stops were 0.60, 2.55 and 1.62 us; with one at a time the turn had none above 0.4, while the convs kept one of 1.3 to 1.8 us, as in before (1.1 to 1.6).
- A small DVE instruction stretches far beside POOL's: DM (128 x 128, two of them) took 0.48, 1.66 and 2.11 us in three surroundings.
